# A graph-attention and state-space block on one core: the label side in float32, key blocks split between GpSimd and the queue, own features by transposes, and a new order of work

## The edit

- `xkv`, `wk`, `wout` and the own keys `skv` are no longer split: `key_sums`, `key_features`, `keys` and `values` use plain float32 matmuls, one for each three.
- The key blocks of batch 0 are made by GpSimd as one product of `kh` and a mask of heads. Those of batch 1 are issued on SyncE's queue right after the first store of the values, ahead of `value_rows`, instead of behind the last store. The waits ahead of the loads of `w1` and `w2` are others.
- ScalarE makes a further, unsplit copy `sf` of the features of each batch, and `own_features` adds four transposes of it into the bank in place of eight matmuls with an identity. It waits for that copy and for the residual of the batch before.
- The order of work on all engines is new, in the start and in the turns.

The diff, with eight spaces of indentation taken off and part of it and much of the context left out (a line with @@ names the engine):

```diff
@@ constants @@
+for h in range(HB):
+    c[h * G:(h + 1) * G, C_HEAD + h] = 1
@@ tiles @@
-xkv_h, xkv_l = sb("xkv_h", [P, KT, KV], F32R), sb("xkv_l", [P, KT, KV], F32R)
 nzkv = sb("nzkv", [P, KV], F32R)
 qw = sb("qw", [P, F], F32R)
-skv_h, skv_l = sb("skv_h", [P, KT, KV], F32R), sb("skv_l", [P, KT, KV], F32R)
+skv = sb("skv", [P, KT, KV])
 bk4 = sb("bk4", [P, D * KT])
@@ tiles @@
@@ SyncE @@
...
     load_adj(1)
+    sp.wait_ge(vo_copied, 1)
+    copies_of_values(0)
     sp.wait_ge(kbd_cleared, 1)
     sp.wait_ge(kh_copied, D * KT)
-    key_blocks(0)
-    sp.wait_ge(vo_copied, 1)
-    copies_of_values(0)
+    key_blocks(1)
     sp.wait_ge(vo_stored, 16)
     value_rows(0, 1, vo_first)
-    sp.wait_ge(low["wk"], 1)
+    sp.wait_ge(kh_ready, D)
     sp.wait_ge(low["wq"], 1)
     load("w1")
-    sp.wait_ge(low["wout"], 1)
-    sp.wait_ge(cond_ready, 1)
+    sp.wait_ge(low["wself"], 1)
+    sp.wait_ge(skv_ready, 1)
+    sp.wait_ge(vo_ready, B // GB)
     load("w2")
...
         copies_of_values(b)
-    key_blocks(1)
     load_xT(2)
@@ GpSimd @@
+    def key_blocks(u):
+        pool.wait_ge(s_const, 16)
+        pool.wait_ge(kh_copied, D * KT)
+        own = const[:, C_HEAD:C_HEAD + HB].unsqueeze(1).unsqueeze(3).broadcast_to([P, D * KT, HB, M])
+        pool.tensor_tensor(kbd[:, u].rearrange("p d k h m -> p (d k) h m"),
+                           kh[:, :, u * M:(u + 1) * M].unsqueeze(2).broadcast_to([P, D * KT, HB, M]), own,
+                           ALU.mult).then_inc(own_blocks, 1)
@@ GpSimd, turn @@
...
     def turn(un, ua, ub, uc):
         take_mlp_params(ub)
+        take_s5_params(ub)
         label_weights(ua)
-        value_blocks(ua)
-        take_s5_params(ub)
         take_gate(uc)
...
         probabilities(ua, 0)
+        value_blocks(ua)
         probabilities(ua, 1)
+        rstd_of(ub, 1)
         if un is not None:
             x_parts(un)
-        rstd_of(ub, 1)
@@ GpSimd, start @@
+    input_scales()
     label_weights(1)
...
     probabilities(0, 1)
-    input_scales()
+    take_mlp_params(0)
+    rstd_of(0, 0)
     take_s5_params(0)
-    rstd_of(0, 0)
+    low_part("w2")
     skip_term(0)
+    probabilities(1, 0)
+    value_blocks(1)
+    probabilities(1, 1)
     x_parts(2)
-    value_blocks(1)
-    probabilities(1, 0)
-    low_part("w2")
-    probabilities(1, 1)
     rstd_of(0, 1)
-    take_mlp_params(0)
     all_turns(pool, turn, turn_bc, turn_c)
@@ ScalarE @@
         act.activation(sf_h[:], bank(feat_bank(u), KT, N), ACT.Copy).then_inc(feat_h, 1)
+    def features_full(u):
+        waited(act, own_added, u)
+        act.wait_ge(feat_l, u + 1)
+        act.activation(sf[:], bank(feat_bank(u), KT, N), ACT.Copy).then_inc(feat_full, 1)
@@ ScalarE, turn @@
     def turn(un, ua, ub, uc):
...
         gelus(uc, 0)
-        queries(ua, 0)
+        features_full(ua)
         gelus(uc, 1)
         s5_input(ub)
+        queries(ua, 0)
         queries(ua, 1)
+        additive(ua)
         gelus(uc, 2)
-        additive(ua)
+        if un is not None:
+            label_float(un)
         keep_y2(uc)
         gelus(uc, 3)
+        exponentials(ua, 0)
+        exponentials(ua, 1)
+        load_gelu_table(ub)
+        transposed(ua, 0)
+        mlp_output(uc)
+        transposed(ua, 1)
         if un is not None:
             tokens_high(un)
-        exponentials(ua, 0)
-        exponentials(ua, 1)
-        transposed(ua, 0)
-        transposed(ua, 1)
-        mlp_output(uc)
         mlp_input(ub)
-        if un is not None:
-            label_float(un)
-        load_gelu_table(ub)
@@ ScalarE, start @@
-    own_keys_high()
-    act.dma_start(bout_rows[:], dram["bout"].broadcast_to([GR, D * F])).then_inc(s_bout, 16)
-    high_part("wout")
-    features_high(0)
-    tokens_high(1)
+    own_keys()
     keys(0)
     keys(1)
+    features_high(0)
+    high_part("wq")
+    tokens_high(1)
+    label_float(0)
+    turn_tables()
+    features_full(0)
     queries(0, 0)
     label_float(1)
+    additive(0)
     queries(0, 1)
-    additive(0)
     exponentials(0, 0)
+    exponentials(0, 1)
     features_high(1)
-    exponentials(0, 1)
     high_part("w1")
     transposed(0, 0)
-    turn_tables()
     transposed(0, 1)
+    features_full(1)
     additive(1)
+    high_part("w2")
     queries(1, 0)
+    s5_weights()
     queries(1, 1)
-    s5_weights()
+    s5_input(0)
     tokens_high(2)
-    s5_input(0)
     exponentials(1, 0)
...
     transposed(1, 0)
-    high_part("w2")
+    transposed(1, 1)
+    label_float(2)
+    mlp_input(0)
     load_gelu_table(0)
-    transposed(1, 1)
-    mlp_input(0)
-    label_float(2)
     all_turns(act, turn, turn_bc, turn_c)
@@ TensorE @@
     def rowsums(u):
+        if u == 0:
+            pe.wait_ge(high["wself"], 1)
+            pe.wait_ge(low["wself"], 1)
         pe.wait_ge(x_high, u + 1)
@@ TensorE @@
...
     def scores(u, t):
         if u == 0:
-            pe.wait_ge(consts_r, 2)
+            pe.wait_ge(consts_r, 1)
+        if t == 0 and u == 0:
+            pe.wait_ge(own_blocks, 1)
         if t == 0:
-            pe.wait_ge(kbd_ready[u % 2], 16 * HB * (u // 2 + 1))
+            waited(pe, kbd_ready[u % 2], 16 * HB * ((u + 1) // 2))
             pe.wait_ge(q_copied, D * KT * (u + 1))
@@ TensorE @@
     def own_features(u):
...
         pe.wait_ge(shifted_s, NT * u + NT)
+        pe.wait_ge(feat_full, u + 1)
+        waited(pe, y_ready, u)
         for t in range(NT):
...
             for k in range(KT):
-                out = ps[:, FEAT, t * F + k * P:t * F + (k + 1) * P]
-                pe.matmul(out, sf_h[:, k, rows_t], ident_r[:], start=t == 0 and k == 0, stop=False,
-                          skip_group_check=True)
-                last = pe.matmul(out, sf_l[:, k, rows_t], ident_r[:], start=False, stop=False,
+                last = pe.matmul(ps[:, FEAT, t * F + k * P:t * F + (k + 1) * P], sf[:, k, rows_t], ident,
+                                 start=t == 0 and k == 0, stop=False, is_transpose=True,
                                  skip_group_check=True)
@@ TensorE, turn @@
     def turn(un, ua, ub, uc):
...
         features(ua)
+        mlp_up(uc, 0)
         condition_part(ua)
-        mlp_up(uc, 0)
         mlp_up(uc, 1)
         queries(ua, 0)
+        ln_transposes(ub, 0)
         queries(ua, 1)
-        ln_transposes(ub, 0)
+        additive(ua)
+        s5_in(ub)
         mlp_up(uc, 2)
-        s5_in(ub)
-        additive(ua)
+        scores(ua, 0)
         mlp_up(uc, 3)
-        scores(ua, 0)
         scores(ua, 1)
...
         mlp_down(uc, 0, ua)
+        mlp_down(uc, 1, ua)
+        mlp_down(uc, 2, ua)
         s5_transposes(ub)
-        mlp_down(uc, 1, ua)
+        prob_transposes(ua, 0)
         own_features(ua)
-        mlp_down(uc, 2, ua)
-        prob_transposes(ua, 0)
         mlp_down(uc, 3, ua)
...
         attend(ua, 0)
+        ln_transposes(ub, 1)
         attend(ua, 1)
-        ln_transposes(ub, 1)
         mlp_transposes(uc)
@@ TensorE, label side @@
     def key_sums():
         pe.wait_ge(cleared, 1)
-        pe.wait_ge(high["xkv"], 1)
-        pe.wait_ge(low["xkv"], 1)
+        pe.wait_ge(loaded["xkv"], 16)
         for k in range(KT):
-            for part in (xkv_h, xkv_l):
-                last = pe.matmul(bank(B7, KV), ones_r[:], part[:, k], start=k == 0 and part is xkv_h,
-                                 stop=k == KT - 1 and part is xkv_l)
+            last = pe.matmul(bank(B7, KV), f32(ones_r[:]), xkv[:, k], start=k == 0, stop=k == KT - 1)
         last.then_inc(kv_sums, 1)
...
     def key_features():
-        pe.wait_ge(high["wself"], 1)
-        pe.wait_ge(low["wself"], 1)
+        pe.wait_ge(loaded["wself"], 16)
         for f in range(KT):
...
             for k in range(KT):
-                three(out, wself_h[:, k, cols], wself_l[:, k, cols], xkv_h[:, k], xkv_l[:, k], k == 0, False)
+                pe.matmul(out, wself[:, k, cols], xkv[:, k], start=k == 0, stop=False, skip_group_check=True)
             if f == 0:
...
     def keys(d):
-        pe.wait_ge(high["wk"], 1)
-        pe.wait_ge(low["wk"], 1)
-        pe.wait_ge(skv_hs, 1)
-        pe.wait_ge(skv_ls, 1)
+        pe.wait_ge(loaded["wk"], 16)
+        pe.wait_ge(skv_copied, 1)
         for f in range(KT):
...
             for k in range(KT):
-                last = three(bank(SCORE + 1 + d, KT, KV)[:, f], wk_h[:, k, cols], wk_l[:, k, cols],
-                             skv_h[:, k], skv_l[:, k], k == 0, k == KT - 1)
+                last = pe.matmul(bank(SCORE + 1 + d, KT, KV)[:, f], wk[:, k, cols], skv[:, k], start=k == 0,
+                                 stop=k == KT - 1, skip_group_check=True)
         last.then_inc(kh_ready, 1)
...
     def values(g):
-        pe.wait_ge(high["wout"], 1)
-        pe.wait_ge(low["wout"], 1)
+        pe.wait_ge(loaded["wout"], 16)
         if g == 0:
...
         for k in range(KT):
-            last = three(out, skv_h[:, k, keys_of], skv_l[:, k, keys_of], wout_h[:, k], wout_l[:, k], k == 0,
-                         k == KT - 1)
```

(165 more changed lines are left out.)

15 lines of the change are left out of this document (1 added, 14 removed).

## What the kernel has to compute

```python
self_feat = vcq @ W_self.T + b_self          # vcq: x beside the condition (0 where a row of x sums to 0)
output = self_feat
for d in range(2):
    A = adj_f if d == 0 else swapaxes(adj_f, 1, 2); A = A[:, :, :20, :]
    cond, vb = A.sum(-1), A @ w_bias + b_bias
    # attention, 16 heads of 16:
    kv = self_feat[:, :20]
    qh, kh = heads(self_feat @ Wq[d].T + bq[d]), heads(kv @ Wk[d].T + bk[d])
    aff = where(cond > 0, qh kh^T / 4, NEG) + vb
    output += softmax(aff) (kv @ Wout[d, head].T) + bout[d]
y = x + relu(output)
# block 2, t = the condition
y_mod = ln(y) * (1 + scale_a) + shift_a
y = y + gate_a * s5(y_mod)                   # complex diagonal recurrence over the 256 tokens
y_mod = (ln(y) * (1 + scale_c) + shift_c) * (1 + scale_ff) + shift_ff
out = y + gate_ff * (gelu(y_mod @ W1 + b1) @ W2 + b2)
```

## The kernel as it stood

| what | value |
|---|---|
| median of three runs | 302.15 us |
| profiled execution: its own time, its span | 301.81 us, 300.0 us |
| busy: PE, PEld | 257.1 us (86%), 241.3 us |
| busy: DVE, ACT, POOL | 204.6 us, 164.8 us, 115.2 us |
| first row sums of batch 2 on PE (end of the start) | 86.24 us |
| first turns, between the same waits on nz | 117.91, 147.03, 176.13, 205.23, 234.32 us: 29.1 us each |
| PE busy in 40 to 50, 50 to 60, 60 to 70, 70 to 80, 80 to 90 us | 10.00, 3.85, 7.26, 6.16, 8.18 us |
| granted clock of PE in the same stretches | 1.00, 0.87, 0.79, 0.66, 0.66 |
| DMA share in the same stretches | 0.81, 0.42, 1.11, 0.14, 0.00 |
| copies into `kbd` | 64, of 5 KB, 2.3 us from issue to landing |

### Its profile

The page is one execution under the profiler, slowest core; times in us unless marked ns, Lnnn a source line. Parts: engine busy times, 40 slices in busy tenths (PEclk is TensorE's granted clock), DMA queues, the critical chain, the costliest instruction groups (busy, mean ns, idle before and its releaser), DMA issues.

```text
span 300.0 us, 5172 instructions
## 1 busy us (share of the span) xinstructions
PE 257.1 (86%) x1902; PEld 241.3 (80%) x1902; DVE 204.6 (68%) x432; ACT 164.8 (55%) x303; POOL 115.2 (38%) x190
## 2 busy tenths in 40 slices
PE   0797898294599999999999999999999999886795
PEld 0595798283399898989898989898989898886694
DVE  1646369657666895699669867976797589649330
ACT  1635045253247818872886388538953893573381
POOL 5782034433945154506440753076207711430100
PEclk9999999877769999999999999999999999999999
DMA  6991396394003002400320032014000200010011
GB/s 213 399 384 40 76 298 224 117 275 135 2 0 102 2 0 58 115 0 2 94 79 1 21 101 55 0 37 129 6 2 0 73 1 2 1 37 0 0 37 35
DMA packets 22043, 23.68 MB, mean 79 GB/s; under 512 B 12721, under 2 KB 17330, under 8 KB 21634
## 3 DMA queue, kind: packets, MB, share of 16 engines
q1 hardware_dynamic: 21056, 22.38, 24.4%
q10 hardware_dynamic: 962, 0.98, 1.0%
HBM read 18.30 MB, written 4.72 MB: 77 GB/s over the span
## 4 chain that ended last, share of the span: by engine, by line
PE 54%; DVE 16%; SPq 12%; ACT 6%; DMA 5%; issue 3%; POOL 3%; ACTq 0%; POOLq 0%
PE ps L844 12%; PE ps L845 11%; PE ps L846 11%; SPq L368 5%; PE ps L961 5%; PE ps L932 3%; SPq L381 3%; SPq L375 3%; PE ps L974 2%; PE ps L983 2%; ACT mt L693 2%; DMA xT<-in_xT 2%; DVE bu L1306 2%; DVE bu L1316 2%; DMA vo_rows<-vo 2%
## 5 line engine op out<-in xcount | busy, mean ns | idle before, releaser
L492 POOL TENSOR_TENSOR soft<-soft,srec 128x640 f32<-128x640 f32 x16 | 23.0, 1457 | 67.6 <-DVE srec L1271 67.5
L844 PE MATMUL ps<-gl_h,w_h 128*128 128x256 f32 x128 | 38.3, 300 | 2.9 <-DVE soft L1263 2.3
L844 PE MATMUL ps<-m_h,w_h 128*128 128x256 f32 x128 | 37.6, 294 | 2.3 <-DVE m_l L1338 2.3
L846 PE MATMUL ps<-gl_h,w_l 128*128 128x256 f32 x128 | 36.1, 282 | 0.0
L845 PE MATMUL ps<-gl_l,w_h 128*128 128x256 f32 x128 | 36.1, 282 | 0.0
L846 PE MATMUL ps<-m_h,w_l 128*128 128x256 f32 x128 | 36.1, 282 | 0.0
L845 PE MATMUL ps<-m_l,w_h 128*128 128x256 f32 x128 | 36.0, 281 | 0.0
L1343 DVE TENSOR_TENSOR gl_l<-late,gl_h 128x512 fp32r<-128x512 f32 x32 | 23.3, 731 | 13.8 <-ACT gl_h L709 13.8
L674 ACT ACTIVATE pT<-ps 128x640 f32<-128x640 f32 x16 | 11.3, 705 | 37.7 <-PE ps L932 37.7
L706 ACT ACTIVATE late<-ps,small 128x256 f32<-128x256 f32 x64 | 26.9, 476 | 3.4 <-PE ps L846 2.9
L844 PEld LDWEIGHTS ps<-gl_h,w_h 128*128 128x128 f32 x128 | 24.3, 190 | 5.3 <-DVE soft L1263 4.3
(11 more groups left out here) (228 smaller groups left out, 748.4 us busy)
## 6 DMA issues: line engine op xcount, KB each, us to landing
adj<-in_adj SPq DMA_DIRECT2D x8, 440.0 KB, 3.5
vo<-ln SPq DMA_DIRECT2D x8, 320.0 KB
xT<-in_xT SPq DMA_DIRECT2D x8, 256.0 KB, 2.8
late<-in_wmod SPq DMA_DIRECT2D x1, 2048.0 KB, 11.2
x<-in_x SPq DMA_DIRECT2D x8, 256.0 KB, 3.9
stage<-in_w SPq DMA_DIRECT2D x2, 1024.0 KB, 6.7
out<-res SPq DMA_DIRECT2D x8, 256.0 KB, 3.8
vo_rows<-vo SPq DMA_DIRECT2D x4, 392.0 KB, 4.8
```

Source lines behind the costliest of these rows:

```text
L492: pool.tensor_tensor(soft[:, t], soft[:, t], srec[:, t].unsqueeze(2).broadcast_to([P, D * H, M]), ALU.mult).then_inc(probs_ready, 1)
L844: pe.matmul(out, wh, xh, start=first, stop=False, skip_group_check=True)
L846: return pe.matmul(out, wl, xh, start=False, stop=last, skip_group_check=True)
```

## Timing with the edit

The edit saved 6.2% of the run time.

The changed kernel takes 282.38 us (281.97 to 283.78, four runs) against 301.41 us for the kernel before beside it: ratio 0.9375, 95% interval 0.932 to 0.943. In a later comparison on another occasion the ratio was 0.9354 (0.9303 to 0.9405), and in its trace the start ended at 73.77 us. Executions of one kernel differ by 1 to 1.5% (the kernel before took 299.33 to 303.58 us in one set of 19), and a trace shows one execution, so differences between traces of under some 2 us are not read as effects unless they stand in every turn.

A forecast was written before the change was run, and what follows sets the result against it. The prediction took SyncE's queue to pace the start until about 86 us, then TensorE to be nearly always busy. 302.15 - 8 (start) - 6 (turns) = 288, one kept back: 289 us, 8 in 10 between 282 and 296.

The forecast's parts named there:

- both of its terms: Start and six turns: 8 us off the start and about 6 us off the turns.
- the start's term: Start, until about 86 us: 8 us less, with SyncE's queue relieved of key-block copies.
- the rows of values come 8 us earlier: Start, SyncE's queue: with both batches' key-block issues out of the line, rows of values estimated 8 us earlier.
- float32 label side: Start: takes splits from ScalarE and VectorE ahead of the keys, worth 1 to 2 us.
- The turns, predicted 6 us: Six turns on TensorE: 2.4 us from own features plus 4 us from waits, about 6 us.
- Own features: Turns, TensorE: four transposes needing 0.44 us replace eight matmuls, 0.4 us a turn, 2.4 over six.
- The waits on nz and on the shifted scores: Turns, TensorE: waits of 2.8 and 2.3 us in all should mostly go, counted as 4 us.
- The one us kept back for a new wait: Whole kernel: 1 us added to 288 for a new wait in the new order, giving 289 us.
- The rival: Turns: extra copy and transposes delay gelus and score shifts, 0.7 us each; start gains nothing: 306 us; slower: 0.03.

## Afterwards

### Why the prediction was right in its direction and range, and where it was wrong

The forecast was 289 us, between 282 and 296; the kernel takes 282.38 us. The time is at the edge of the range because both of its terms were too small, and the reason given for the first was mostly the wrong one: that the start's term came out near its size at all was luck, as the order of work at its end, which the prediction did not count, made up for the queue.

**Main cause.** The gain of 19 us comes in two halves, and in both it is the order of work more than the operations. In the turns the new order takes TensorE's waits away: with the old order of the turns put back alone, the kernel took 294.77 us, 11.0 us more, and a turn went from 27.47 to 29.08 us (some 2 us of the 11.0 are a first turn longer than before, 31.96 us against 29.78, as the old order does not fit the new start). In the start the splits and copies no longer stand between two steps that are waited for: with the key blocks and the splits of w2 and w1 put back together it took 297.93 us, 15.5 us more, the start ending at 89.5 us instead of 75.0 (85.9 in the kernel before).

**The start, predicted 8 us, measured 10.9.** The step was "the rows of values come 8 us earlier, as 11 us of key-block issues of batch 1 leave the line". This step failed. The row loads start at 53.79 us instead of 58.20, 4.4 us earlier. They wait for the stores of the values, which land about 19 us after the first of the last seven is issued (from 37.89 to about 57.1 us before, from 34.84 to 53.8 after), and behind that the issues had been hidden but for about 1 us; the rest is that the stores themselves start 3 us earlier (with the float32 label side alone, in the kernel before, they started at 35.17 us, which is 2.7 of these 3). And the rows no longer decide: GpSimd makes the value block of batch 1 at 68.30 us, before at 68.53, but behind the first product of the probabilities, with 0.9 us of waiting for rows in the whole run instead of 11.5. With both batches' key blocks back in the queue the kernel took 286.23 us: the queue is worth 2.4 us, known to about 2 (4.5 us at the end of the start in its trace). In its place:
- The split of w2, 1.8 us on ScalarE and 4.5 us on GpSimd, stood between the two halves of batch 1's probabilities. With it alone put back the kernel took 288.15 us, 4.4 us more; in the one traced execution, of 290.22 us, the start ended 9.0 us later. The prediction had not looked past the value block.
- It isn't enough by itself. With it moved ahead in the kernel before, together with the sums of batch 1's second half, the time was 302.13 us against 301.52. There the state-space layer of batch 0 ended the start (its normalisation at 85.5 us; at 84.5 in the kernel before, level with the attention of batch 1), and the moved split held VectorE up for 4 us more. That the start gains only where both chains become shorter is read from these traces; no run shortened the second chain alone. In the changed kernel the scan of batch 0 begins at 61.5 us instead of 68.1. What lies ahead of it there: the first normalisation, which the stores release at 53.80 us instead of 57.16, and the scores of batch 1, for whose key blocks TensorE had waited 5.4 us. With the split of w1 alone put back at its late place, in this second chain, the kernel took 281.13 us against 282.46, so no gain of its move by itself is seen.
- The float32 label side was put at 1 to 2 us; alone in the kernel before it gave 2.1 us (299.75 against 301.52). This holds.

How the 10.9 us divide among these is open, as they overlap: the key blocks and the two splits put back alone sum to 5.5 us by the medians and to 13.1 us by the ends of the start in their traces; together they cost 15.5 and 14.4.

**The turns, predicted 6 us, measured 9.7.** The mechanism held, its size didn't.
- Own features: 0.4 us a turn predicted from eight matmuls in 0.84 us and transposes at 0.11 each (four measured 0.35 us to the next matmul, not 0.44). With the eight matmuls put back the turn was 0.45 us longer and the kernel took 286.27 us, 2.5 us more. Right, but only in the new order: in the old one, with the transposes, the turn was 29.08 us against 29.10, since TensorE then waited for GpSimd's product of the probabilities.
- The waits on nz and on the shifted scores: they were 0.56 and 0.46 us in each of five turns and all of them went; the prediction took 4 of the 5.1 us. This is the undersized term. With 2.7 us for the own features in six turns it makes 7.8 of the 9.7 us. Of the rest, 0.6 us stand in the four middle turns (1.63 us each, of which these two explain 1.47), 0.3 in the last and 0.9 in the first, which had no such waits and still became 1.4 us shorter; the granted clock in its first 3 us was 0.64 before and 1.00 after. No run takes this rest apart.
- The one us kept back for a new wait: TensorE's waits did not grow. The rest behind the turns took 0.7 us more, though in it a wait of 2.3 us on the scan's output left and new ones came to 1.2 us. The granted clock in this stretch was 0.95 instead of 1.00, and the 220 matmuls were busy for 30.8 us instead of 28.6. The new order there is worth nothing either way: in five other kernels that have it the rest took 36.2 us at a clock of 1.00, as long as the 36.25 before; in the second trace of the changed kernel it took 36.8, at 0.95. Why the clock fell there no run here tells.

**The rival** (the extra copy and the later transposes push the turns, and the start is bound by transfers) was refuted: ScalarE is busy 19.9 us of a turn of 27.47, and TensorE waits for it in no middle turn. Transfers do bind a part of the start, 13.0 us of the chain in which the value stores land, and the gain came all the same.

### What to carry to other kernels

Behind a queue's long line of issues, look for the wait that stands next in it: as far as the stores ahead of it are still under way, taking issues out of the line gives nothing (here about 1 us for 11 us of issues). At a hand-over from a start to a steady loop list every chain that feeds the loop, with its end; if two end within 1 us, as here at 85 us, moving the filler out of one can give nothing until the other is shorter too (302.13 us against 301.52 here). A cheaper operation on the busiest engine pays only where its next input is already there: the own features gave 0.45 us a turn or nothing, by the order alone.

### What the runs showed of the hardware that wasn't expected

VectorE and GpSimd can hold each other up for as long as one instruction lasts. Two normalising instructions of VectorE took 0.73 us by themselves and 4.83 us beside GpSimd's split of 4.51 us, ending where it ended (63.6 and 63.1 us); a 2-element step on GpSimd took 0.19 us by itself and 2.15 us beside VectorE's split of 2.26 us; and the two splits together stretched GpSimd's from 4.5 to 6.57 us. The Trainium skill, SBUF — State Buffer, "Who interferes with whom", says that a VectorE instruction in a 2-port mode, or with two SBUF inputs where GpSimd reads SBUF, contends with GpSimd, and that the later one blocks fully until the first is done. The three cases agree with it in their times.

In the kernel with the key blocks and both splits put back, TensorE was busy for 4.85 us of 80 to 90 us and the granted clock there was 0.50, the lower of its two levels (1.2 GHz). It was still 0.50 in the stretch behind, from 89.4 to 92.0 us, in which TensorE was busy throughout, and the first feature matmuls started 0.21 us apart instead of 0.12. So here the waits at the end of the start also made the matmuls behind them slower.
